# Moving root, product and transpose steps in a fused mixing, FFN and spline kernel

## What was changed

GpSimd makes the root of y of rows c = 1 to 3 in batches 0 to 2 one row earlier, behind `seeded` and ahead of the addition of the residual; ScalarE sums the squares for it at the end of the row before, ahead of `q1_row`; VectorE does x1 of these rows ahead of the mixer steps of the row. In the pairs of batch 0, GpSimd does `exponentials` ahead of the low weight products. In the tail, TensorE transposes the ranges behind the fifth look-up and makes the range look-up behind the sixth.

```diff
--- before.py
+++ after.py
@@ -487,15 +487,20 @@
             low_product(3)
             low_product(4)
 
+            def y_root(t):
+
+                c = t % TC
+                g.wait_ge(s["y_mean_square"], t + 1)
+                g.tensor_tensor(stat[:, RS, c:c + 1], stat[:, SSQEPS, c:c + 1], half[:, :], ALU.pow).then_inc(s["y_root"], 1)
+
             def rows(t, first=True, second=True, cap=None, weigh=None):
 
                 c, c1 = t % TC, (t - 1) % TC
                 if second:
                     g.wait_ge(s["variance_ready"], t)
                     g.tensor_tensor(stat[:, RSTD, c1:c1 + 1], stat[:, VAREPS, c1:c1 + 1], half[:, :], ALU.pow).then_inc(s["variance_root"], 1)
-                if first:
-                    g.wait_ge(s["y_mean_square"], t + 1)
-                    g.tensor_tensor(stat[:, RS, c:c + 1], stat[:, SSQEPS, c:c + 1], half[:, :], ALU.pow).then_inc(s["y_root"], 1)
+                if first and (c == 0 or t >= NCH - TC):
+                    y_root(t)
                 if cap is not None:
                     exponentials(shares[cap])
                 if second and t < NCH:
@@ -503,6 +508,8 @@
                     g.tensor_tensor(xf[:, c1, :], xf[:, c1, :], gam[:, :], ALU.mult).then_inc(s["gamma_applied"], 1)
                 if weigh is not None:
                     seeded(weigh)
+                if first and c + 1 < TC and t < NCH - TC:
+                    y_root(t + 1)
                 if first:
                     g.wait_ge(s["mixed_ready"], t + 1)
                     g.tensor_tensor(z[:, t, :], z[:, t, :], xf[:, c, :], ALU.add).then_inc(s["residual_added"], 1)
@@ -517,12 +524,16 @@
 
             def mix(b, i):
                 _, weigh, _, cap = mixing(b, i)
-                if cap is not None and i < PAIRS:
-                    exponentials(shares[cap])
                 if weigh is not None:
                     seeded(weigh)
 
+            def mix_first(b, i):
+                cap = mixing(b, i)[3]
+                if cap is not None:
+                    exponentials(shares[cap])
+
             def iteration(b, last):
+                mix_first(b, -1)
                 mix(b, -1)
                 for j in range(PAIRS):
                     e = PAIRS * b + j
@@ -532,6 +543,7 @@
                     g.tensor_tensor(h_lo[:, j, :], Tg[:, j % 2, :], h_hi[:, j, :], ALU.subtract).then_inc(s["hidden_low"], 1)
                     if b > 0 and j == 0:
                         rows(TC * b, first=False)
+                    mix_first(b, j)
                     if b == 0:
                         for i in unpack_with(j):
                             low_product(i)
@@ -676,16 +688,21 @@
                     a.wait_ge(s["signs_turned"], t)
                 a.activation(sgn[:, :], xf[:, t % TC, :], ACT.Sign).then_inc(s["signs_ready"], 1)
 
+            def y_squares(t):
+
+                c = t % TC
+                a.wait_ge(s["y_ready"], t + 1)
+                a.activation(junk[:, :], y_bank(c), ACT.Square, accum_out=stat[:, SSQ, c:c + 1]).then_inc(s["y_squares_summed"], 1)
+                a.wait_ge(s["y_squares_summed"], t + 1)
+                a.activation(stat[:, SSQEPS, c:c + 1], stat[:, SSQ, c:c + 1], ACT.Copy, scale=1.0 / C, bias=1e-6 / 64.0).then_inc(s["y_mean_square"], 1)
+
             def rows(t, first=True, second=True, third=True, mixes=(None, None, None, None)):
 
                 c, c1 = t % TC, (t - 1) % TC
                 if second:
                     deviations(t - 1)
-                if first:
-                    a.wait_ge(s["y_ready"], t + 1)
-                    a.activation(junk[:, :], y_bank(c), ACT.Square, accum_out=stat[:, SSQ, c:c + 1]).then_inc(s["y_squares_summed"], 1)
-                    a.wait_ge(s["y_squares_summed"], t + 1)
-                    a.activation(stat[:, SSQEPS, c:c + 1], stat[:, SSQ, c:c + 1], ACT.Copy, scale=1.0 / C, bias=1e-6 / 64.0).then_inc(s["y_mean_square"], 1)
+                if first and (c == 0 or t >= NCH - TC):
+                    y_squares(t)
                 if first and c == 0:
                     q1_row(t)
                 if third and t != NCH - 1:
@@ -711,6 +728,8 @@
                         squares(mixes[2])
                     a.wait_ge(s["mixed_ready"], t + 1)
                     a.activation(stat[:, NMEAN, c:c + 1], stat[:, SUM, c:c + 1], ACT.Copy, scale=-1.0 / C).then_inc(s["mean_ready"], 1)
+                    if c + 1 < TC and t < NCH - TC:
+                        y_squares(t + 1)
                 if first and c + 1 < TC:
                     q1_row(t + 1)
 
@@ -954,15 +973,18 @@
             pe.wait_ge(s["chosen_copied"], B - 1)
             look_up(range(4))
             turn_chosen(B - 1)
-            look_up(range(4, 8))
+            look_up(range(4, 5))
             pe.wait_ge(s["ranges_updated"], B)
             for i in range(2):
                 nc.tensor.transpose(ps[0:TILES, 3, P * i:P * (i + 1)], run[:, i, :], ident[:, :]).then_inc(s["ranges_turned"], 1)
+            look_up(range(5, 6))
             pe.wait_ge(s["ranges_in_parts"], 3)
+            pe.wait_ge(s["chosen_copied"], B)
             for c in range(NCH):
                 last = nc.tensor.matmul(ps[:, Y0 + 1, 12 * c:12 * (c + 1)], ohT[:, c * P:(c + 1) * P],
                                         look_part[:, :, :].rearrange("p a b -> p (a b)"), start=True, stop=True)
             last.then_inc(s["range_looked_up"], 1)
+            look_up(range(6, 8))
 
 
         @block.vector
@@ -1171,15 +1193,21 @@
                 if third:
                     v.wait_ge(s["gamma_applied"], t - 1)
                     nc.vector.tensor_tensor(xf[:, c2, :], xf[:, c2, :], bet[:, :], ALU.add).then_inc(s["beta_applied"], 1)
+                def x1():
+                    v.wait_ge(s["y_root"], t + 1)
+                    v.wait_ge(s["first_rows_loaded" if t < TC else "rows_loaded"], 16 if t < TC else 16 * (B - 1))
+                    nc.vector.scalar_tensor_tensor(z[:, t, :], y_bank(c), stat[:, RS, c:c + 1], z[:, t, :],
+                                                   ALU.mult, ALU.add).then_inc(s["x1_ready"], 1)
+
+                early = first and c > 0 and t < NCH - TC
+                if early:
+                    x1()
                 if start:
                     start()
                 add_own(w)
                 floor_under(w)
-                if first:
-                    v.wait_ge(s["y_root"], t + 1)
-                    v.wait_ge(s["first_rows_loaded" if t < TC else "rows_loaded"], 16 if t < TC else 16 * (B - 1))
-                    nc.vector.scalar_tensor_tensor(z[:, t, :], y_bank(c), stat[:, RS, c:c + 1], z[:, t, :],
-                                                   ALU.mult, ALU.add).then_inc(s["x1_ready"], 1)
+                if first and not early:
+                    x1()
                 if not first:
                     first_factor(r)
                 if first:
```

## What the kernel has to compute

```
def mixer(r, k, v, w, u, cond):                 # a decaying scan over time, both ways
    ek  = exp(min(k, 30));  ekv = ek * v
    num = scan(ekv) + scan_back(ekv) - ekv + exp(min(u + k, 30)) * v
    den = scan(ek)  + scan_back(ek)  - ek  + exp(min(u + k, 30))
    return sigmoid(r) * num / max(den, 1e-8) * (0.8 + 0.2 * tf(cond))

def ffn(x):                                     # weights are unpacked from 4-bit codes
    h = silu(x @ w_gate.T) * (x @ w_up.T)       # inner size 1408
    y = h @ w_down.T
    return y / sqrt(mean(y * y) + 1e-6)

def splines(x):
    xf = layernorm(x) * gamma + beta
    tile_idx = best of 64 tiles by sign(xf)     # each tile owns 8 channels
    x_slice = xf[tile's 8 channels]
    mn, mx = min and max over all tokens of the tile
    delta = piecewise linear in (x_slice - mn) / (mx - mn), by tables of the tile
    return x + delta put back at the 8 channels

x = x + ffn(mixer(x, side, side, w0, u0, cond))
x = x + splines(mixer(x, side, side, w1, u1, cond))
```

## The kernel as it stood

| what | value |
| --- | --- |
| median of 3 runs | 603.02 us (602.9 to 603.13) |
| the profiled execution's own time | 603.06 us |
| its span | 601.3 us |
| TensorE busy | 407.9 us (68%) |
| VectorE busy | 494.4 us (82%) |
| ScalarE busy | 326.9 us (54%) |
| GpSimd busy | 359.3 us (60%) |
| chain that ended last | VectorE 44%, TensorE 19%, issue 18%, ScalarE 6%, GpSimd 5% |
| idle of VectorE before x1 (L1181), 9 of 16 times for the root (L498) | 28.5 us |

### Profiler output for the unedited kernel

How to read it: one execution, slowest core, us unless ns; L and a number is a source line. 1 busy time by engine, 2 the same in 40 slices (tenths; PEclk the granted TensorE clock), 3 DMA queues, 4 the chain that set the end, 5 groups by cost and what they waited for, 6 DMA issues and landing times.

```text
span 601.3 us, 6121 instructions
## 1 busy us (share of the span) xinstructions
PE 407.9 (68%) x1866; PEld 185.2 (31%) x1878; DVE 494.4 (82%) x712; ACT 326.9 (54%) x628; POOL 359.3 (60%) x299
## 2 busy tenths in 40 slices
PE   0000156777866689869796997897879979996800
PEld 0000012233323234324352443343424424543500
DVE  3989847899998948999986789999867799486597
ACT  2643603555546877545666774465677544358405
POOL 2484674977765674765666567467474844536146
PEclk9999997898899899979887999797979989998555
DMA  7500020000024010001000210001000000220004
GB/s 253 194 18 17 1 70 17 19 17 18 19 86 159 19 70 19 27 11 35 19 35 1 70 37 17 19 17 37 18 1 11 26 0 1 101 80 0 1 1 107
DMA packets 14513, 25.06 MB, mean 42 GB/s; under 512 B 3152, under 2 KB 3344, under 8 KB 14480
## 3 DMA queue, kind: packets, MB, share of 16 engines
q1 hardware_dynamic: 13040, 24.62, 11.6%
q0 software_dynamic: 1440, 0.04, 0.7%
HBM read 20.42 MB, written 4.24 MB: 41 GB/s over the span
## 4 chain that ended last, share of the span: by engine, by line
DVE 44%; PE 19%; issue 18%; ACT 6%; POOL 5%; POOLq 0%; DVEq 0%; ACTq 0%
DVE F L1034 11%; DVE G L1041 7%; DVE F L1050 3%; PE ps L938 3%; PE ps L940 3%; PE ps L939 3%; DVE G L1066 3%; DVE ps L1058 3%; PE ps L835 2%; DVE Tg L1266 2%; DVE Tg L1270 2%; PE ps L836 2%; PE ps L837 2%; DVE xs L1215 2%; PE ps L885 2%
## 5 line engine op out<-in xcount | busy, mean ns | idle before, releaser
L835 PE MATMUL ps<-base_hi,wg_hi 128*128 128x512 f16 x352 | 140.8, 400 | 79.2 <-DVE Tg L1266 42.1
L836 PE MATMUL ps<-base_lo,wg_hi 128*128 128x512 f16 x352 | 140.1, 398 | 0.0
L837 PE MATMUL ps<-base_hi,wg_lo 128*128 128x512 f16 x352 | 139.7, 397 | 0.0
L532 POOL TENSOR_TENSOR h_lo<-Tg,h_hi 128x512 f16<-128x512 f32 x44 | 51.9, 1179 | 98.8 <-ACT h_hi L788 98.7
L938 PE MATMUL ps<-wd_hi,h_hi 128*128 128x512 f16 x176 | 70.8, 402 | 30.2 <-DVE xf L1190 17.3
L788 ACT ACTIVATE h_hi<-Tg 128x512 f16<-128x512 f32 x44 | 27.7, 629 | 108.5 <-DVE Tg L1270 108.5
L1041 DVE TENSOR_TENSOR_SCAN G<-ps,F 128x512 f32<-128x512 f32 x64 | 78.9, 1275 | 1.1
L835 PEld LDWEIGHTS ps<-base_hi,wg_hi 128*128 128x128 f16 x352 | 35.6, 101 | 134.1 <-DVE Tg L1266 53.7
L419 POOL TENSOR_TENSOR ekv<-E,vs 128x512 f32<-128x512 f32 x32 | 40.7, 1271 | 54.8 <-ACT E L582 34.3
L940 PE MATMUL ps<-wd_hi,h_lo 128*128 128x512 f16 x176 | 70.0, 398 | 0.6
L939 PE MATMUL ps<-wd_lo,h_hi 128*128 128x512 bf16 x164 | 66.0, 403 | 0.0
(11 more groups left out here) (169 smaller groups left out, 890.5 us busy)
## 6 DMA issues: line engine op xcount, KB each, us to landing
kbuf<-in_kT SPq DMA_DIRECT2D x32, 256.0 KB, 3.1
xTb<-in_xT SPq DMA_DIRECT2D x4, 1024.0 KB, 5.0
z<-in_x SPq DMA_DIRECT2D x4, 1024.0 KB, 10.7
out<-z SPq DMA_DIRECT2D x16, 256.0 KB, 2.7
h_lo<-in_gu_pack SPq DMA_DIRECT2D x1, 704.0 KB, 6.5
xf<-in_gu_scale SPq DMA_DIRECT2D x1, 704.0 KB, 7.8
z<-in_dn_pack SPq DMA_DIRECT2D x1, 640.0 KB, 11.7
h_hi<-in_dn_scale SPq DMA_DIRECT2D x1, 640.0 KB, 12.2
```

Of the source, the lines that this page charges most:

```text
L532: g.tensor_tensor(h_lo[:, j, :], Tg[:, j % 2, :], h_hi[:, j, :], ALU.subtract).then_inc(s["hidden_low"], 1)
L835: nc.tensor.matmul(dst, wg_hi[:, m, cols], base_hi[:, m, :], start=(m == 0), stop=False)
L836: nc.tensor.matmul(dst, wg_hi[:, m, cols], base_lo[:, m, :], start=False, stop=False)
L837: return nc.tensor.matmul(dst, wg_lo[:, m, cols], base_hi[:, m, :], start=False, stop=(m == CT - 1))
```

## Forecast, written ahead of the run

The prediction took VectorE, busy 82% of the span, to bound the kernel nearly everywhere. Its terms, -2.3 (batch 0) - 3.2 (tail) + 5.2 (token rows) = -0.3 us, gave 602.7 us, range 600.2 to 605.0.

## Timing with the edit

Change in run time: +0.39%.

The kernel became slower. Its median is 604.72 us (16 runs, 602.32 to 608.21) where the kernel before, timed beside it, has 602.73 us (16 runs, 602.33 to 603.13): a ratio of 1.0039, 95% interval 1.0027 to 1.0051. The spread is a part of the result: 5.9 us after, 0.8 us before.

The account below looks back on a forecast made before the run.

Parts of the forecast that it names:

- the strongest way to slower: At batch changes, TensorE's longer stop lowers granted clock: 1 us more per batch, 605.7 us; slower by over 0.2%: 0.27.
- The mechanism in the rows: Token rows of batches 0 to 2: later mixing and squares ahead of the copy delay TensorE's next batch, +1.75 us each.
- the 4.62 us wait for the root of y: Token rows of batches 0 to 2: VectorE's wait ends together with ScalarE's tanh (0.16 us between), so is no prize.
- Batch 0: Pairs of batch 0: with exponentials first, VectorE's 2.32 us wait for GpSimd's product goes, -2.3 us.
- The tail: Tail: turning the ranges behind one look-up, not four, lets it start at about 565.3 instead of 568.5 us, -3.2 us.

## Looking back

### Why the prediction was wrong

The main cause, outright: the new order of the token rows delays ScalarE's copy of the quotients, on which TensorE's next batch starts, by 2.16 us at each of three changes of batch, and in the longer stop TensorE's clock often falls, which costs another 4.0 us on the median. Together that is more than the other two parts of the change gain. Without the row part the kernel took 595.95 us instead of 604.72; with the row part alone 613.76 us, against 602.72 before; with TensorE kept busy in its stops by products that nobody reads, 600.71 us.

- **The step that failed: the clock was left out of the sum.** The prediction summed to 602.7 us, no change, and named the fall of the granted clock after TensorE's longer stop only as the strongest way to slower, at 1 us for each batch and 605.7 us. It is the likely case: all 16 runs of the kernel after lie above the longest run with the stops filled. In the profile after, the granted clock is 0.57 over the first 4 us of batch 2, against 1.00 before, and a change with the fall costs 3.8 us instead of 2.16, so 1.7 us for the fall; 4.0 us are between two and three such falls. The Trainium skill, "TensorE: Matmul & The Clock Gate", Part 1, says that the clock has just these two levels while no more than two cores of a die are busy, and that the number of slow products at a kernel's start differs from run to run. The traces agree: products take 0.63 or 0.38 us, and batch 0 starts with 6 to 14 slow ones in the eight profiled executions. In the middle of the kernel the falls vary as well: the runs of 602.3 to 608.2 us shrink to 599.9 to 601.8 us once the stops are filled.
- **The mechanism in the rows was right, its size too small.** It was put at +1.75 us for each change of batch; without the clock it measured 2.16 us at each: 0.65 us from x1 in front of the second row's mixer steps, 0.70 us from the root of y ahead of the variance root, 0.81 us from the squares ahead of the copy. The prediction had 1.0 us for the first two together. The difference is mostly GpSimd's variance root: it now runs beside a VectorE subtraction and takes 0.99 us instead of 0.54. The judgement that the 4.62 us wait for the root of y is no prize held: in the kernel with the copy put ahead of the squares, putting the root back behind the variance root made x1 wait 10.4 us more in all, and the kernel 1.4 to 1.6 us faster.
- **Batch 0 was put at 2.3 us and gave 4.8 us by its order.** The prediction counted the whole wait of 2.32 us for GpSimd's product as gone. It fell by 1.5 us only: the product does start at 93.66 us, as forecast, when ScalarE's input is there, but VectorE is ready for it earlier than before. For the new order also takes GpSimd's weight products out of the way of VectorE's: the wide weight product ahead of the scans takes 0.69 us where it took 2.50 us in two of the pairs, while a later one grows from 1.64 to 2.50 us. The prediction priced the wait and not the collision of the two engines.
- **The tail was right:** 3.2 us forecast, 3.35 us in the trace, and the wait for the turned ranges fell from 4.07 to 0.97 us.

With the measured terms the sum is -4.8 - 3.3 + 6.5 + 4.0 = +2.4 us; the medians differ by 2.0 us. The 4.0 us are themselves a difference of two medians, so only the other three terms are tested by this: without the clock they give 601.1 us, and the kernel with the stops filled took 600.71. That 602.7 us came within 2.0 us of the result is in part luck: 2.5 us too little gain in batch 0 hid half of the 5.3 us that the clock and the rows cost beyond the forecast.

### What to carry to other kernels

A long wait is worth what the instruction behind it would do if it ended earlier: here the 4.6 us before x1 ended together with another chain (variance root, normalisation, then tanh in the same list), and shortening the wait by lengthening that chain lost time. Before a small instruction is moved ahead on an engine that seems idle, look for what stands behind it in that list and whether TensorE's next start hangs on it. Where TensorE's start is delayed, add the lower clock to the price, and take a median of many runs: one execution shows only some of the falls.

### What was not expected of the hardware

- **The length of a stop does not settle whether the clock falls.** TensorE stops twice at a change of batch, with four transposes between. In the kernel after, stops of 1.00 and 1.84 us at the change to batch 1 left the first products at 0.38 us, and stops of 1.97 and 1.84 us at the change to batch 2 were followed by products of 0.63 us. In the kernel with the squares, root and x1 of a row back in their old places, stops of 1.01 and 1.03 us were followed by slow products as well. Over all traces the clock fell at 5 of 6 changes with a second stop of 1.84 us, at 3 of 15 with one of 1.02 or 1.03 us, and at none of the three with the stops filled. With the longer stop the fall is the commoner case here; what decides in the single case stays open.
- **Filling the stops pays.** Twelve useless products of 0.22 us per change of batch, on an engine that waits anyway, made the kernel 4.0 us faster and narrowed its spread from 5.9 to 1.9 us.
- **VectorE and GpSimd lengthen one another's work.** The same 128 x 1024 product of 16-bit numbers takes 0.69 us on VectorE while GpSimd waits and 2.50 us while GpSimd makes its own, and GpSimd's root of 128 numbers takes 0.54 us alone and 0.99 us beside VectorE's subtraction (which took 1.08 us there and 0.68 us in the next row). The Trainium skill, "SBUF — State Buffer", section "SBUF: two separate sides", says that an instruction of VectorE with two inputs in SBUF and one of GpSimd that reads SBUF share a pair of ports as an exclusive lock, so that the later one waits for the whole instruction of the earlier. The trace agrees. In the third row of batch 1 after the change, GpSimd's addition of the residual, VectorE's subtraction and GpSimd's variance root overlap:

```profile
326.99 1.26 POOL L515 TENSOR_TENSOR z<-z,xf 128x512 f32<-128x512 f32 x1
327.72 1.08 DVE L1229 TENSOR_TENSOR base_lo<-xTb,base_hi 128x512 f16<-128x512 f32 x1
328.22 0.99 POOL L501 TENSOR_TENSOR stat<-stat,half 128x1 f32<-128x1 f32 x1
```

The subtraction ends 0.55 us behind the addition and the root 0.41 us behind the subtraction, each about as if it had begun when the other engine was done. Before the change, VectorE stood idle for x1 while the variance root ran, and the root took 0.54 us.
